# The opening of a two-layer graph kernel (first layer norm, node tables, context sums) made one stage by tiles, with three-part fp32r products and the first edge stage's preparation inside it

## What was changed

`stage_constants`, `stage_norm` and `stage_context` go; one stage, `stage_open`, does their work. What was prepared at the start of `stage_edges` is done in it too, and the results are handed over in tensors of the class `EdgeParts`. In parts:

- x is loaded in five groups, each with its own semaphore; the two weights and biases are loaded from ScalarE's queue at once; the loads for the index arrays come later from that queue.
- Statistics are taken by groups of five tiles. The loop over tiles is written out, not a hardware loop.
- ScalarE writes the normalized tile straight to `C`, and takes both copies of the turned tile out of PSUM (plain, and rounded to fp32r); VectorE makes the remainder (`low`). The weights are split in the same way once.
- Each of the two products of a tile is six fp32r matmuls of 512 columns (high by high, high by low, low by high, for two blocks), with three PSUM banks for each.
- VectorE keeps a running maximum of the keys, and puts the index arithmetic between the tiles.
- The keys are lowered tile by tile; the exponential is taken in place and written out.
- The edge stage's inputs are loaded by SyncE behind the index stores, and prepared by VectorE while TensorE sums the context. `agg` is cleared by ScalarE once the sums are there.

```diff
--- before
+++ after
@@ removed whole: stage_constants, stage_norm, stage_context @@
-def stage_constants(c, ctx):
...
-def stage_norm(c, tag, groups, keep):
...
-def stage_context(c, tag, softmax):
...
@@ stage_edges @@
-def stage_edges(c, tag):
+def stage_edges(c, tag, e):
...
+        base_i, src_i, rel, far_i = e.base_i, e.src_i, e.rel, e.far_i
+        wb_hi, wb_lo, w2_hi, w2_lo, b2_parts, two = e.wb_hi, e.wb_lo, e.w2_hi, e.w2_lo, e.b2_parts, e.two
...
-                for dst, src in loads:
-                    sp.dma_start(dst, src).then_inc(loaded, 16)
                 both(sp, sp_pass)
...
-                dve.memset(c.agg, 0.0).then_inc(zeroed, 1)
-                dve.wait_ge(loaded, 16 * len(loads))
...
-                dve.tensor_copy(far_i[:, :], far[:, :]).then_inc(flag, 1)
-                dve.wait_ge(zeroed, 1)
...
-                act.wait_ge(cut, 1)
                 both(act, act_pass)
...
+class EdgeParts:
...
+def stage_open(c, tag, e):
...
+    ROW_SLOTS, CT_SLOTS, BANKS = 3, 3, 3
...
+            @block.sync
+            def _(sp):
+                x = c.i["x"].rearrange("(t p) d -> p t d", p=TP)
+                for g in range(NG):
+                    for a, b in ROWS:
+                        sp.dma_start(c.X[a:b, g * GROUP:(g + 1) * GROUP, :], x[a:b, g * GROUP:(g + 1) * GROUP, :]).then_inc(x_in[g], 16)
+                for t in range(NT):
+                    sp.wait_ge(s["node_out"], t + 1)
+                    for a, b in ROWS:
+                        sp.dma_start(c.table0[t * TP + a:t * TP + b, :], rows[a:b, t % ROW_SLOTS, :]).then_inc(stored[t % ROW_SLOTS], 16)
+                sp.wait_ge(c.prep_stored, 16 * 7)
+                sp.dma_start(gb[:, 0, :], c.i["mix0_gamma"]).then_inc(s["ctx_in"], 16)
+                sp.dma_start(gb[:, 1, :], c.i["mix0_beta"]).then_inc(s["ctx_in"], 16)
+                sp.dma_start(wqT, blocks(c.i["wq0_t"])).then_inc(s["ctx_in"], 16)
+                sp.dma_start(bq, blocks(c.i["bq0"])).then_inc(s["ctx_in"], 16)
+                sp.dma_start(dst_i, c.i["dst_t"]).then_inc(s["edge_in"], 16)
+                sp.dma_start(e.base_i[:, :], c.i["dst_base"]).then_inc(s["edge_in"], 16)
+                sp.dma_start(e.src_i[:, :], c.i["src_t"]).then_inc(s["edge_in"], 16)
+                sp.dma_start(b2, c.i["b2_0"]).then_inc(s["edge_in"], 16)
+                sp.wait_ge(s["kv_out"], NT)
+                for j in range(ROW_SLOTS):
+                    sp.wait_ge(stored[j], 32 * len(range(j, NT, ROW_SLOTS)))
+                sp.dma_start(wb_in[0:DE, :], c.i["edge_w0"]).then_inc(s["edge_in"], 16)
+                sp.dma_start(wb_in[DE:2 * DE, :], c.i["edge_w0"]).then_inc(s["edge_in"], 16)
+                sp.dma_start(w2_in, blocks(c.i["w2_0"])).then_inc(s["edge_in"], 16)
...
+            @block.scalar
+            def _(act):
+                for i, name in enumerate(("node_w0", "kv_w0")):
+                    act.dma_start(w_raw[:, :, i * N:(i + 1) * N], blocks(c.i[name])).then_inc(s["w_in"], 16)
+                for i, name in enumerate(("node_b0", "kv_b0")):
+                    act.dma_start(bias[:, i, :], c.i[name]).then_inc(s["bias_in"], 16)
+                act.dma_start(c.att[:, :, :], c.i["gat_vectors"]).then_inc(c.prep_stored, 16)
+                eps = c.eps[0:TP, :]
+
+                def scale(t):
+                    stats.normalize(act, c.C[:, t, :], c.X[:, t, :], t).then_inc(s["row_scaled"], 1)
+
+                def keep(t):
+                    act.wait_ge(s["turned"], t + 1)
+                    act.activation(c.CT[:, :, t * TP:(t + 1) * TP], turned_bank(t), ACT.Copy).then_inc(s["kept"], 1)
+                    if t >= CT_SLOTS:
+                        act.wait_ge(s["kv_prod"], t - CT_SLOTS + 1)
+                    act.activation(ct_hi[:, t % CT_SLOTS, :, :], turned_bank(t), ACT.Copy).then_inc(s["rounded"], 1)
+
+                act.wait_ge(c.ready, 1)
+                stats.root(act, 0, eps)
+                for t in range(3):
+                    scale(t)
+                act.wait_ge(s["w_in"], 32)
+                for i in range(2):
+                    for kb in range(KB):
+                        act.activation(w_hi[:, kb, i * N:(i + 1) * N], w_raw[:, kb, i * N:(i + 1) * N], ACT.Copy).then_inc(s["w_high"], 1)
+                stats.root(act, 1, eps)
+                keep(0)
+                keep(1)
+                act.wait_ge(s["w_split"], 2 * KB)
+                act.dma_start(ends[:, 0, :], c.i["gat_dst"]).then_inc(s["ends_in"], 16)
+                act.dma_start(ends[:, 1, :], c.i["gat_dst_rows"]).then_inc(s["ends_in"], 16)
+                act.dma_start(src, c.i["gat_src"]).then_inc(s["src_in"], 16)
+                for t in range(NT):
+                    if t % GROUP == 0 and t and t // GROUP + 1 < NG:
+                        stats.root(act, t // GROUP + 1, eps)
+                    if t + 3 < NT:
+                        scale(t + 3)
+                    if t + 2 < NT:
+                        keep(t + 2)
+                act.wait_ge(s["prepared"], 1)
+                for out, made_here in ((c.gpart, at_row[:, 1, :]), (c.gnum[:, 0, :], block_of[:, 0, :]), (c.gnum[:, 1, :], at_row[:, 0, :]),
+                                       (c.gnum[:, 2:4, :], halves), (c.gint[:, 0, :], src), (c.gint[:, 1, :], ends[:, 0, :])):
+                    act.dma_start(out, made_here).then_inc(c.prep_stored, 16)
+                for t in range(NT):
+                    act.wait_ge(s["k_low"], t + 1)
+                    act.activation(K[:, t, :], K[:, t, :], ACT.Exp).then_inc(s["k_exp"], 1)
+                act.wait_ge(s["summed"], 1)
+                for b in range(KB):
+                    act.activation(c.agg[:, b, :], c.ones[:, 0:1].broadcast_to([128, AGGW]), ACT.Copy, scale=0.0).then_inc(
+                        s["zeroed"], 1)
+                act.wait_ge(s["var_ready"], 1)
+                act.activation(st[:, 2, :], st[:, 1, :], ACT.Sqrt).then_inc(s["std_ready"], 1)
...
+                def low(t):
+                    dve.wait_ge(s["rounded"], t + 1)
+                    dve.wait_ge(s["kept"], t + 1)
+                    dve.tensor_tensor(ct_lo[:, t % CT_SLOTS, :, :], c.CT[:, :, t * TP:(t + 1) * TP],
+                                      ct_hi[:, t % CT_SLOTS, :, :].bitcast(F32), ALU.subtract).then_inc(s["split"], 1)
...
+                group_stats(0)
+                stats.factors(dve, 0)
+                for i in range(2):
+                    for kb in range(KB):
+                        dve.wait_ge(s["w_high"], i * KB + kb + 1)
+                        part = slice(i * N, (i + 1) * N)
+                        dve.tensor_tensor(w_lo[:, kb, part], w_raw[:, kb, part], w_hi[:, kb, part].bitcast(F32),
+                                          ALU.subtract).then_inc(s["w_split"], 1)
+                group_stats(1)
+                stats.factors(dve, 1)
+                low(0)
+                dve.wait_ge(s["bias_in"], 32)
+                filler = numbers()
+                for t in range(NT):
+                    if t + 1 < NT:
+                        low(t + 1)
+                    if t:
+                        raise_top(t - 1)
+                    m = t + 2 * GROUP
+                    if m < NT:
+                        if m % GROUP == 0:
+                            dve.wait_ge(x_in[m // GROUP], 32)
+                        stats.moments(dve, c.X[:, m, :], m)
+                        if m % GROUP == GROUP - 1:
+                            stats.spread(dve, m // GROUP)
+                    dve.wait_ge(s["node_prod"], t + 1)
+                    if t >= ROW_SLOTS:
+                        dve.wait_ge(stored[t % ROW_SLOTS], 32 * (t // ROW_SLOTS))
+                    dve.tensor_tensor(rows[:, t % ROW_SLOTS, :], node_bank(t), bias[:, 0, :], ALU.add).then_inc(s["node_out"], 1)
+                    if t % GROUP == 0 and t and t // GROUP + 1 < NG:
+                        stats.factors(dve, t // GROUP + 1)
+                    if t >= 4:
+                        for ins in filler:
+                            prep(ins)
+                            break
+                    dve.wait_ge(s["kv_prod"], t + 1)
+                    dve.tensor_tensor(c.kv[:, t, 0:N], kv_bank(t), bias[:, 1, :], ALU.add).then_inc(s["kv_out"], 1)
+                raise_top(NT - 1)
+                for ins in filler:
+                    prep(ins)
+                dve.sem_inc(s["prepared"], 1)
...
+                for t in range(NT):
+                    dve.tensor_tensor(K[:, t, :], K[:, t, :], top_all, ALU.subtract).then_inc(s["k_low"], 1)
...
+                dve.wait_ge(s["edge_in"], 16 * 7)
+                do2 = Chain(dve, s["edge_prep"])
...
+                dve.wait_ge(s["summed"], 1)
+                dve.wait_ge(s["ctx_in"], 64)
...
+                dve.wait_ge(s["max_turned"], 1)
+                do2(dve.tensor_reduce(e.far[:, :], c.ps[7][0:1, 0:128], AX.X, ALU.max))
+                do2(dve.tensor_scalar(e.far[:, :], e.far[:, :], float(WIN), None, ALU.is_ge))
```

(79 more changed lines are left out.)

497 lines of the change are left out of this document (159 added, 338 removed).

## What the kernel has to compute

```python
xn = _layernorm(x, axis=-1)
x = x + _L0_gnn_ref(xn, edge_index, edge_attr_64, W1, b1, W2, b2, Wg, bg, gamma, beta) \
      + _L0_mix_ref(xn[None], W_qk, b_qk, W_v, b_v, gamma, beta)[0]
```

## Baseline

| | us |
|---|---|
| median of three runs | 4620.17 |
| the profiled execution's own time | 4617.27 |
| its span, first to last instruction | 4615.4 |
| x loaded and first measurement (L345) | 21.14 |
| first product of the norm stage (L417) | 35.49 |
| key maximum begins (L1420) | 130.03 |
| context sums begin (L1502) | 154.63 |
| context normalization begins (L1440) | 179.47 |
| clearing of the edge sums begins (L831) | 196.33 |
| first index copy of the edge stage (L715) | 217.28 |
| first whole row of the edge stage (L723) | 223.38 |

### One profiled run, no edit

The page is one execution under the profiler, slowest core; times in us unless marked ns, Lnnn a source line. Parts: engine busy times, 40 slices in busy tenths (PEclk is TensorE's granted clock), DMA queues, the critical chain, the costliest instruction groups (busy, mean ns, idle before and its releaser), DMA issues. The chain is left out here.

```text
span 4615.4 us, 89373 instructions
## 1 busy us (share of the span) xinstructions
PE 3955.0 (86%) x24603; PEld 3551.1 (77%) x24603; DVE 3065.5 (66%) x7098; ACT 1756.9 (38%) x3674; POOL 2186.9 (47%) x2101
## 2 busy tenths in 40 slices
PE   7499999999999996699799677777777689999993
PEld 3399999999999996599688566666666568888883
DVE  5588888888888886555433423333332379999998
ACT  2144444444444442445322100000000279989971
POOL 0054444444444440100000277777777178877881
PEclk9699999999999998799899756666665589999996
DMA  3155555555555550000344433333333223232225
GB/s 111 53 176 166 168 168 166 168 168 167 166 168 168 167 166 23 21 17 6 104 151 151 128 105 105 105 104 105 105 105 105 59 53 77 58 74 69 64 48 119
DMA packets 226473, 508.49 MB, mean 110 GB/s; under 512 B 51777, under 2 KB 93783, under 8 KB 219910
## 3 DMA queue, kind: packets, MB, share of 16 engines
q0 software_dynamic: 116736, 313.66, 23.8%
q1 hardware_dynamic: 106677, 188.37, 14.3%
q10 hardware_dynamic: 2875, 4.22, 0.3%
HBM read 433.58 MB, written 72.49 MB: 110 GB/s over the span
## 5 line engine op out<-in xcount | busy, mean ns | idle before, releaser
L626 POOL DMA_INDIRECT big<-table,e_idx x784 | 763.9, 974 | 975.5 <-DVE e_idx L715 447.5
L979 POOL DMA_INDIRECT big<-table,e_idx x784 | 745.4, 951 | 946.0 <-DVE e_idx L1015 707.5
L997 PE MATMUL psum<-e_near_hot,big 128*128 128x64 f32 x3136 | 602.4, 372 | 276.1 <-issue 190.3
L997 PEld LDWEIGHTS psum<-e_near_hot,big 128*128 128x128 f32 x3136 | 579.9, 283 | 309.3 <-issue 226.4
L2204 POOL DMA_INDIRECT g_S<-gsrc,g_idx x512 | 658.8, 1287 | 185.3 <-issue 159.9
L693 ACT ACTIVATE e_hT_hi<-psum 128x256 fp32r<-128x256 f32 x784 | 302.0, 385 | 897.4 <-PE psum L645 897.4
L723 DVE TENSOR_TENSOR big<-psum,big 128x512 f32<-128x512 f32 x784 | 539.8, 689 | 46.6 <-PE psum L645 33.5
L1039 DVE TENSOR_TENSOR big<-big,psum 128x128 f32 x196 | 56.6, 289 | 662.1 <-PE psum L997 585.8
L657 PE MATMUL psum<-e_w_hi,e_hT_lo 128*128 128x256 f32 x1568 | 443.0, 283 | 0.0
L657 PE MATMUL psum<-e_w_lo,e_hT_hi 128*128 128x256 f32 x1568 | 441.3, 281 | 0.0
L657 PE MATMUL psum<-e_w_hi,e_hT_hi 128*128 128x256 f32 x1568 | 440.7, 281 | 0.0
(11 more groups left out here) (390 smaller groups left out, 9082.8 us busy)
## 6 DMA issues: line engine op xcount, KB each, us to landing
big<-in_attr_t SPq DMA_DIRECT2D x392, 128.0 KB
g_rest<-gpart SPq DMA_DIRECT2D x128, 256.0 KB
big<-table,e_idx POOLq DMA_INDIRECT x1568, 2.9
table<-C SPq DMA_DIRECT2D x26, 896.0 KB
table<-n_rows SPq DMA_DIRECT2D x24, 896.0 KB
experts<-g_region SPq DMA_DIRECT2D x15, 560.0 KB
g_S<-gsrc,g_idx POOLq DMA_INDIRECT x512
table<-n_rows SPq DMA_DIRECT2D x25, 224.0 KB
```

Source lines behind the costliest of these rows:

```text
L626: pool.indirect_dma_start(G[:, j % 2, q, :], None, table, bass.IndirectOffsetOnAxis(idx[:, j, q:q + 1], 0)).then_inc(s[f"G_in{j % 2}{q}"], 16)
L979: pool.indirect_dma_start(G[:, j % n, q, :], None, c.table1, bass.IndirectOffsetOnAxis(idx[:, j, q:q + 1], 0)).then_inc(s[f"G_in{j % n}"], 16)
L997: last = pe.matmul(acc[:, b, :], G[:, j % n, q, b * 128:(b + 1) * 128], onehot[:, q, :], start=q == 0 and (b == 0 or s is sems[1]), stop=q ...
```

## Timing with the edit

Change in run time: -1.2%.

The changed kernel took 4561.32 us (median of 4 runs, 4559.01 to 4563.15), beside 4619.94 for the kernel before (4 runs); the ratio is 0.9876, with a 95% interval of 0.9859 to 0.9893. The forecast was 4559. The time is right, but partly by two errors that cancel: ahead of the edge stage the change gained 65.7 us and not 61.3, and the edge stage itself, which I had taken as unchanged, lost 9.1. These two come from single profiled executions, which lie 54.0 us apart where the medians lie 58.6 apart, so each is good to a few us.

What follows compares the result with a forecast made beforehand. TensorE bounds the edge stage, taken as unchanged, so gains lie ahead: 13.5 + 34.6 + 0 + 13.2 = 61.3 us. 4617.3 less 61.3 is 4556.0; with 2.9 for the median, 4559, range 4547 to 4576.

Steps and rivals of the forecast that it cites:

- First product: Opening up to TensorE's first product: 22.0 instead of 35.49 us, gain 13.5, bounds 9 and 17; weights taken to land at 15.
- Loop: Loop of 25 tiles: TensorE 2.99 us a tile, plus 1 for VectorE and 2 for starting slowly, 77.8 in all.
- the slow start: Head of the loop: TensorE, idle until then, starts slowly, adding 2 us (bounds 0 and 4).
- the rival: Loop: VectorE sets the pace, its operations costing full length, 3.5 us in tiles 4 to 14; 4564, chance 0.13.
- Last product to first sum: Between loop and context sums: last add, last maximum, transposes and spreading, first lowered tile, table load, exponential; 6.7 us in all.
- Sums: Context sums on TensorE: same shapes, so 24.8 us kept, slow clock at their head included; bounds 21.7 and 24.8.
- Behind the sums: End of sums to first whole row of the edge stage: 30.8 us, a 7.9 wait for the root included; gain 13.2.
- the two dear switches: ScalarE on the new path: two table switches with drains of about 1.38 us add 2.8; 4562, chance 0.05.
- Preparation under the sums: Edge stage's preparation on VectorE, hidden beneath the context sums: done at 128, sums ending at 131.3.
- The quick opening: Opening: weights land at 9 to 11 us and TensorE does not start slowly; 4552, chance 0.08.
- tiles of 3.5 or 3.65: Loop: 3.5 us if VectorE sets the pace (4564, chance 0.13), 3.65 if hand-over between engines holds it (4575, 0.07).
- a half clock through the loop: Loop and sums: TensorE stays at its lower clock, a tile taking 6.0 us and the sums 43; 4649, chance 0.03.

Runs made afterwards that it cites:

- e4_plain: Changed kernel with node and key products made as before, in plain fp32 instead of the three fp32r parts: 4575.60 us, ratio to the kernel before 0.9903.
- e6_latemax: Changed kernel without the running maximum of the keys, one strided reduce behind the loop instead: 4571.40 us, ratio to the kernel before 0.9896.
- e1_place: Changed kernel with the edge stage's tensors moved back to the SBUF addresses they had before the change: 4552.88 us, ratio to the kernel before 0.9854.
- e9_data: Changed kernel with 800 bytes left free ahead of `idx`, so `attr_parts` and the four tensors behind it lie where they lay before: 4548.88 us.
- e12_hot: Changed kernel with 800 bytes left free behind `near_hot`, so `attr_parts` and the four tensors behind it lie where they lay before: 4548.91 us.

## Afterwards

### Why the prediction was right, point by point

- **First product**, 22.0 forecast, 20.44 measured. The weights landed at 9.7 and not at 15, at the bound named for queues that share evenly. The statistics came last, as that bound said. But it meant a first product at 18.5: I had not counted that the split stands behind the first root and three scaled tiles on ScalarE, so that it began at 13.53 though the weights had been there since 9.7.
- **Loop**, 77.8 forecast, 77.0 from the first product to the last. The tile was 3.04 for 2.99, and the slow start cost 1.9 for 2: the first twelve products took 4.7 us, later ones 2.8. VectorE's load was as forecast: the remainders (L1323) of eleven tiles start from 35.00 to 69.17, 3.11 us a tile for 3.1, with no wait between them. The 1 us that I added for it was not paid, since TensorE kept its 3.03 a tile all the same; over eleven tiles VectorE fell back by 0.9 us, and with three banks for each product TensorE did not have to wait for it. Its operations overlapped as in the earlier trace rows, 0.33 apart at a length of 0.42. The rule of the Trainium skill (VectorE: DVE Perf Modes, "The DRAIN you can't avoid") would have made it the pace, at 3.5 us a tile by the sum in the rival; no row here bears that out for these forms, and the section itself says that a next operation that is not held starts earlier. So VectorE was at its limit in these tiles, and this rival was nearer than the length of the loop shows. e4_plain shows that the shape of the product is what shortened the tile.
- **Last product to first sum**, 6.7 forecast, some 6.1: spreading took 2.7 and not 3.5, since TensorE was still at full clock (1.00 from 96 to 100; its six products there took 1.13 us for 1.89). The index stores beside it were not hidden, as I had them: the table load stands behind them in ScalarE's queue and started at 101.70, when the last was issued at 101.68. e6_latemax, where the load came long before the first lowered tile, shows what that cost: 1.2 us between this tile and the first sum.
- **Sums**, 24.8 forecast, 25.05 from the first sum to the reciprocal behind the last. The slow clock returned all the same; it was 0.50 from 104 to 108.
- **Behind the sums**, 30.8 forecast, 29.1. The new wait for the root was there as counted: root done at 12.26 for 12.3, VectorE waiting 7.58 for 7.9. The next VectorE instruction, 4.53 behind the end of the stage by the earlier trace rows, came after 1.47; what made up the other 3 before is not shown by any row. (SyncE issued the seven loads in that gap, from 192.29 to 196.03, and they are gone from it now; no run tests whether they held VectorE.) The change won only half of that, because the attribute transfers now end last (2.58 us of waiting), as the bound of 2 us for them had it. ScalarE's table load cost the 1.28 of the row and nothing beside it: it began 0.02 behind the clearing, and the root started 0.01 behind its end. So the two dear switches had no part.
- **Preparation under the sums**: done 4.6 us before they ended; forecast 3.3.
- **Where it failed**: "no instruction of it changes, so all that the change can give or take lies ahead of it". The instructions were the same and the stage was 9.1 us longer, since handing tensors over from the opening moved others in SBUF. Seven executions with the new places of the tile data have edge stages of 1540.7 to 1541.8, seven with the old ones (the kernel before among them) 1528.1 to 1533.0, across every other edit. Behind that stage, 2859.4 us became 2862.0, which is inside the scatter. Without the placement loss the forecast would have been 6 to 10 us too high (e1_place, e9_data, e12_hot), with 65.7 us of gain against 61.3; the errors offset each other, and that the time came within 2.3 us of the forecast is luck.
- **Rivals.** The quick opening (4552) was right about its cause, the weights, but the slow start that it left out was there. The others had no part: tiles of 3.5 or 3.65, or a half clock through the loop (1.00 from 24.4 on).

What is not settled is why 800 bytes matter. The time is lost behind the two products that read `attr_parts`, but in e9_data and e12_hot all five tensors move together at fixed distances. So it is not known which of them it is, whether reading or writing them is what gets slower, or whether their place relative to `big` counts. A run that moved one at a time was not made.

### What to carry to other kernels

When a change adds or moves an allocation, compare the pace of a long loop behind it (instructions in a fixed stretch) before and after, even where its code is untouched: 0.6% on 784 tiles took back a seventh of this gain, and 800 free bytes gave it back. Cost a moved piece by what is queued behind it on its new engine: clearing on ScalarE was free except for the square root behind it, and half of it placed behind the root gave 6.2 us in the trace, and 0.8 to 7.0 in the medians of three pairs. An engine without a single wait is at its limit even where it does not yet set the pace, as VectorE was for eleven tiles here. An early load pays in small pieces only until something else is last; here loading x in pieces was worth 20 us, and measuring piece two sooner nothing.

### What the runs showed of the hardware

The unexpected: the SBUF addresses of tensors set the pace of a loop bound by TensorE (1540.8 against 1532.6 us for the same program, 4628.6 against 4620.6 us in all), at the same granted clock of 1.00 and with TensorE recorded busy all the time. A transfer of 3.1 MB beside 1.5 MB from another engine's queue was whole at 27.1 us, while the other queue's second half megabyte, issued half a microsecond behind its first, was in 9.6 us after its issue.
